# Two full attentions of a four-layer kernel: scores computed twice, the second time with keys on partitions

## The diff under test

Both full attentions use a new phase that works on four heads (a quad) at a time. For each quad it makes the scores with queries on partitions, only to find the least of each row (32 "units" of one head and query tile); the leasts are split into two bf16 numbers, turned by TensorE and written as extra rows of the query operand. Then scores are made again with keys on partitions ("columns": 128 keys by 512 queries of one head, a "step" being one key tile and query half for the four heads), so that exp's result is already the moving operand of the product with v. v has a column of ones, which gives the row sum; the division comes after the product, on the small output. In l0a the bias that depends on distance is added by VectorE to the columns near the diagonal only (the rest takes a constant as exp's bias). Units of the next quad are interleaved with the columns of this one. The end phase turns the output and uses one 128-row product instead of four.

```diff
         def split(eng, n):
             eng.wait_ge(full_ready[n], BANKS)
-            source = full[n][:].rearrange("p (t n) -> p t n", n=P)
-            if n == 0 and buckets is not None:
-                source = source[:, :, ::-1]
-            by_tile = [x[:].rearrange("p (t n) -> p t n", n=P) for x in (part[n][0], rest[n])]
-            eng.tensor_copy(by_tile[0], source).then_inc(parts_ready[n], 1)
+            source = full[n][:, ::-1] if n == 0 and buckets is not None else full[n][:]
+            eng.tensor_copy(part[n][0][:], source).then_inc(parts_ready[n], 1)
             eng.wait_ge(parts_ready[n], 1)
-            eng.tensor_tensor(by_tile[1], source, by_tile[0], ALU.subtract)
+            eng.tensor_tensor(rest[n][:], source, part[n][0][:], ALU.subtract)
             eng.drain()
...
-                sp.wait_ge(vec_ready, 4)
-                sp.dma_start(vec_dram, vec[:]).then_inc(stored, 16)
+                sp.wait_ge(above_ready, 1)
+                sp.dma_start(vec_dram, above[:]).then_inc(stored, 16)
...
+                dve.tensor_scalar(above[:], vec[:], vec[:, 2 * L - 1:2 * L], None, ALU.subtract).then_inc(above_ready, 1)
...
+Q4 = 4
+FAR = 6 * P
+NEAR = 2 * P
+AUG, K_ROWS = 64, 72
+def column_attention_phase(nc, S, name, heads, causal, operands, v_sb, O, w_out, bias_rows=None):
+    D = E // heads
+    QUADS, HALVES = heads // Q4, L // BANK
+    PER = BANK // P
+    steps = [(hf, kt) for hf in range(HALVES) for kt in range(PER * (hf + 1) if causal else NT)]
+    units = [(hf, qt, hh) for hf in range(HALVES) for qt in range(PER * hf, PER * hf + PER) for hh in range(Q4)]
+    NS, NU = len(steps), len(units)
+    OPS, BIASES, PT = 3, 2, 3
...
+    def far_cols(i):
+        hf, kt = steps[i]
+        return min(BANK, max(0, FAR - P * kt - BANK * hf))
+    def near_cols(i):
+        hf, kt = steps[i]
+        return (far_cols(i), min(BANK, max(0, FAR + NEAR - P * kt - BANK * hf))) if bias_rows is not None else (0, 0)
...
+    unit_end = spread()
...
+        v = sb("v", [P, NT, heads, D + 1])
...
+        def _(sp):
+            sp.wait_ge(zeroed, 1)
+            for b in range(OPS * Q4):
+                sp.dma_start(kT[b][NP3 * D:AUG, :], zero[NP3 * D:AUG, :]).then_inc(k_zeroed, 16)
+            for g in range(QUADS):
+                for hh in range(Q4):
+                    h, b = Q4 * g + hh, op_slot(g, hh)
+                    if g >= OPS:
+                        sp.wait_ge(columns, column_use(step_of(g - OPS + 1, 0) - 1, hh) + 1)
+                    for dst, dram in ((qT[b], operands[0]), (kT[b], operands[1])):
+                        for j in range(NP3):
+                            sp.dma_start(dst[j * D:(j + 1) * D, :], dram[j, h * D:(h + 1) * D, :]).then_inc(qk_ready[b], 16)
+                    sp.dma_start(qT[b][NP3 * D:K_ROWS, :], zero[NP3 * D:K_ROWS, :]).then_inc(qk_ready[b], 16)
+                    if bias_rows is not None:
+                        if g >= BIASES:
+                            sp.wait_ge(lows, (g - BIASES + 1) * NU)
+                            sp.wait_ge(far_ready, Q4 * (g - BIASES) + hh + 1)
+                        row = bias_rows[h, :]
+                        sp.dma_start(bias[bias_slot(g, hh)][:], bass.AP(row.tensor, row.offset, [[1, P], [1, BIAS_COLS]])).then_inc(bias_ready[bias_slot(g, hh)], 16)
+                        if g >= OPS:
+                            sp.wait_ge(near_added, nears_before[step_of(g - OPS + 1, 0)])
+                        sp.dma_start(near[b][:], bass.AP(row.tensor, row.offset + FAR, [[1, P], [1, NEAR]])).then_inc(near_ready[b], 16)
...
+            pool.memset(v[:], 1.0)
+            pool.drain()
+            pool.tensor_copy(v[:, :, :, 0:D], v_sb[:].rearrange("p t (h d) -> p t h d", d=D)).then_inc(v_ready, 1)
...
+                for hf in range(HALVES):
+                    pool.wait_ge(row_copied, HALVES * g + hf + 1)
+                    cols = slice(hf * BANK, (hf + 1) * BANK)
+                    for hh in range(1, Q4):
+                        pool.tensor_copy(qT[op_slot(g, hh)][AUG:K_ROWS, cols], qT[op_slot(g, 0)][AUG:K_ROWS, cols]).then_inc(rows_done, 1)
...
+                if use >= 2:
+                    pe.wait_ge(lows, use - 1)
+                for j in range(0, unit_keys(k), BANK):
+                    m = min(BANK, unit_keys(k) - j)
+                    mm = pe.matmul(ps[:, 2 * (use % 2) + j // BANK, 0:m], qT[b][0:K_ROWS, qt * P:(qt + 1) * P], kT[b][0:K_ROWS, j:j + m], start=True, stop=True)
+                mm.then_inc(scored, 1)
...
+            def column(g, i, hh):
+                hf, kt = steps[i]
+                n, b, a = step_of(g, i), op_slot(g, hh), first_col(i)
+                use = column_use(n, hh)
+                if kt == 0:
+                    pe.wait_ge(row_copied, HALVES * g + hf + 1)
+                    if hh:
+                        pe.wait_ge(rows_done, (Q4 - 1) * (HALVES * g + hf) + hh)
+                if use >= 2:
+                    pe.wait_ge(p_ready, use - 1)
+                out, diagonal = ps[:, 4 + use % 2, :], causal and kt // PER == hf
+                mm = pe.matmul(out[:, a:BANK], kT[b][0:K_ROWS, kt * P:(kt + 1) * P], qT[b][0:K_ROWS, hf * BANK + a:(hf + 1) * BANK], start=True, stop=not diagonal)
+                if diagonal:
+                    mm = pe.matmul(out[:, a:a + P], ident_b[:], after_b[:], start=False, stop=True)
+                mm.then_inc(columns, 1)
...
+                for hh in range(Q4):
+                    pe.wait_ge(p_ready, column_use(n, hh) + 1)
+                    mm = pe.matmul(ps[hh * 32:hh * 32 + D + 1, 6, a:BANK], v[:, kt, Q4 * g + hh, :], pT[n % PT][:, hh, a:BANK],
+                                   start=(kt == 0), stop=(i == last_step[hf]))
+                mm.then_inc(multiplied, 1)
...
+            def turn_rows(g, hf):
+                pe.wait_ge(rows_ready, HALVES * g + hf + 1)
+                misc_free("rows", g, hf)
+                for j in range(PER):
+                    mm = pe.matmul(ps[AUG:K_ROWS, 7, j * P:(j + 1) * P], rows[:, g % 2, PER * hf + j, :, :].rearrange("p h s -> p (h s)"), S.ident[:], start=True, stop=True)
+                mm.then_inc(rows_turned, 1)
+            def turn_out(g, hf):
+                pe.wait_ge(u_ready, HALVES * g + hf + 1)
+                misc_free("out", g, hf)
+                for j in range(PER):
+                    mm = pe.transpose(ps[:, 7, j * P:(j + 1) * P], U[:, hf, j * P:(j + 1) * P], S.ident[:])
+                mm.then_inc(u_turned, 1)
+            for k in range(NU):
+                unit(0, k)
+            for g, hf in rows_before:
+                turn_rows(g, hf)
+            for n in range(QUADS * NS + 2):
+                g, i = divmod(n, NS)
+                if g < QUADS:
+                    begin, end = (unit_end[i - 1] if i else 0), unit_end[i]
+                    ks = list(range(begin, end)) if g + 1 < QUADS else []
+                    for hh in range(Q4):
+                        column(g, i, hh)
+                        for k in ks[hh * len(ks) // Q4:(hh + 1) * len(ks) // Q4]:
+                            unit(g + 1, k)
+                if 1 <= n <= QUADS * NS:
+                    product(n - 1)
+                for x in rows_at.get(n, []):
+                    turn_rows(*x)
+                for x in out_at.get(n, []):
+                    turn_out(*x)
...
+            def exp(n, hh):
+                g, i = divmod(n, NS)
+                h, use, a, mid = Q4 * g + hh, column_use(n, hh), first_col(i), far_cols(i) if bias_rows is not None else 0
+                nb, ne = near_cols(i)
+                if n >= PT:
+                    act.wait_ge(multiplied, n - PT + 1)
+                act.wait_ge(columns, use + 1)
+                source, to = ps[:, 4 + use % 2, :], pT[n % PT][:, hh, :]
+                if ne > nb:
+                    act.wait_ge(near_added, nears_before[n] + hh + 1)
+                if mid:
+                    act.wait_ge(far_ready, h + 1)
+                    last = act.activation(to[:, 0:mid], source[:, 0:mid], ACT.Exp, bias=far[:, h:h + 1], scale=-1.0)
+                if mid < BANK:
+                    last = act.activation(to[:, max(a, mid):BANK], source[:, max(a, mid):BANK], ACT.Exp, scale=-1.0)
+                last.then_inc(p_ready, 1)
+            def copy_rows(g, hf):
+                act.wait_ge(rows_turned, HALVES * g + hf + 1)
+                act.activation(qT[op_slot(g, 0)][AUG:K_ROWS, hf * BANK:(hf + 1) * BANK], ps[AUG:K_ROWS, 7, :], ACT.Copy).then_inc(row_copied, 1)
+            def copy_out(g, hf):
+                act.wait_ge(multiplied, step_of(g, last_step[hf]) + 1)
+                if g:
+                    act.wait_ge(u_turned, HALVES * (g - 1) + hf + 1)
+                act.activation(U[:, hf, :], ps[:, 6, :], ACT.Copy).then_inc(u_ready, 1)
...
+                add = S.mask[:, L - m:L] if bias_rows is None else bias[bias_slot(g, hh)][:, P * qt:P * qt + L]
+                dve.wait_ge(scored, use + 1)
+                if use >= 2:
```

(95 more changed lines are left out.)

168 lines of the change are left out of this document (added).

## What the kernel has to compute

```python
def _L0_attn_ref(x, wq, bq, wk, bk, wv, bv, wo, bo, rel_bias):
    ...
    scores = jnp.einsum('bhqd,bhkd->bhqk', q, k) / np.sqrt(HEAD_DIM)
    ctx = jnp.arange(Lx, dtype=jnp.int32)
    relative = ctx[None, :] - ctx[:, None]
    bucket_ids = relative_position_bucket(relative)
    bias = rel_bias[bucket_ids]
    bias = jnp.transpose(bias, (2, 0, 1))
    attn = jax.nn.softmax(scores + bias[None], axis=-1)
    out = jnp.einsum('bhqk,bhkd->bhqd', attn, v)
    out = out.transpose(0, 2, 1, 3).reshape(Bx, Lx, C)
    return jnp.einsum('blc,dc->bld', out, wo) + bo
...
def _L1_attn_ref(x, Wq, Wk, Wv, Wo):
    ...
    scores = jnp.einsum('bhqd,bhkd->bhqk', q, k) / jnp.sqrt(jnp.float32(HS))
    causal = jnp.tril(jnp.ones((SL, SL), dtype=bool))
    scores = jnp.where(causal, scores, jnp.float32(-jnp.inf))
    attn = jax.nn.softmax(scores, axis=-1)
    out = jnp.einsum('bhqk,bhkd->bhqd', attn, v)
    out = out.transpose(0, 2, 1, 3).reshape(BS, SL, ED)
    return out @ Wo
...
x = _layernorm(x + _L0_attn_ref(x, ...), axis=-1)
x = _layernorm(x + _L0_ffn_ref(x, ...), axis=-1)
x = _layernorm(x + _L1_attn_ref(x, ...), axis=-1)
...
```

## Baseline

| | before |
|---|---|
| median of 3 runs, us | 3291.7 |
| lowest and highest, us | 3269.86, 3421.09 |
| span of the profiled execution, slowest core, us | 3237.9 |
| spans of the 8 cores, us | 3222.7 to 3237.9 |
| mean granted TensorE clock of the cores | 0.887 to 0.893 |
| busy: PE, DVE, ACT, POOL | 81%, 66%, 60%, 26% |
| l0a attention phase, from first matmul to last product, us | 47.9 to 344.6 |
| l1a attention phase, the same, us | 779.8 to 985.4 |

### One profiled run, no edit

One profiled execution on the slowest core, in us unless ns is written; L12 is line 12 of the kernel. 1 busy time (PEld: TensorE's weight loads), 2 busy tenths in 40 slices (PEclk: granted clock), 3 DMA queues, 4 the chain that ended last, 5 costly groups with the idle time before them and its releaser, 6 DMA issues. The chain is left out here.

```text
span 3237.9 us, 53443 instructions; the slowest of 8 cores (3222.7 to 3237.9 us)
## 1 busy us (share of the span) xinstructions
PE 2608.9 (81%) x17024; PEld 1827.9 (56%) x17024; DVE 2130.9 (66%) x6060; ACT 1951.3 (60%) x4650; POOL 828.3 (26%) x797
## 2 busy tenths in 40 slices
PE   6999587874995234699999999979448989989896
PEld 3555366662554122366666666656336777777775
DVE  4999477665993999267777777622335666666664
ACT  4999376753881232267777777623216777777773
POOL 1000245421000488100000000000035555555550
PEclk7999799996996666589999999989658999999997
DMA  3222100001000122211011101010020000000000
GB/s 99 68 67 63 64 1 1 1 1 52 17 20 18 39 78 78 54 28 28 16 28 28 29 14 35 1 53 1 17 78 2 27 28 13 23 15 27 8 1 4
DMA packets 77087, 99.27 MB, mean 31 GB/s; under 512 B 11181, under 2 KB 60890, under 8 KB 75610
## 3 DMA queue, kind: packets, MB, share of 16 engines
q1 hardware_dynamic: 76554, 95.33, 10.2%
q0 software_dynamic: 256, 0.52, 0.1%
HBM read 70.73 MB, written 25.10 MB: 30 GB/s over the span
## 5 line engine op out<-in xcount | busy, mean ns | idle before, releaser
L578 PE MATMUL l2a_att_ps<-l2a_att_kT,l2a_att_qT 68*128 68x512 f32 (+3 forms) x1536 | 579.3, 517 | 18.2 <-DMA l2a_att_kT<-l2a_k_node 18.2
L578 PEld LDWEIGHTS l2a_att_ps<-l2a_att_kT,l2a_att_qT 68*128 68x128 f32 x1536 | 275.1, 199 | 232.5 <-issue 202.0
L652 ACT ACTIVATE l2a_att_other<-l2a_att_ps 128x512 f32<-128x512 f32 (+3 forms) x384 | 184.7, 490 | 243.6 <-PE l2a_att_ps L578 243.6
L713 DVE TENSOR_TENSOR l2a_att_s<-l2a_att_ps,l2a_att_other 128x512 f32<-128x512 f32 (+3 forms) x384 | 208.5, 555 | 155.4 <-ACT l2a_att_other L652 151.9
L718 DVE CUSTOM_DVE_ANT_0 l2a_att_s<-l2a_att_s,mask 128x128 f32<-128x128 f32 (+7 forms) x256 | 194.2, 759 | 34.8 <-issue 1.4
L1285 DVE CUSTOM_DVE_ANT_0 l3f_layers_s<-l3f_layers_ps,l3f_layers_mask 128x160 f32<-128x160 f32 x384 | 108.8, 321 | 145.8 <-PE l3f_layers_ps L1127 139.5
L641 ACT ACTIVATE l2a_att_s<-l2a_att_s,l2a_att_least 128x128 f32<-128x128 f32 (+7 forms) x256 | 197.8, 773 | 0.0
L548 POOL COPY l2a_att_weight<-l2a_weight 128x16 f32<-128x16 f32 x16 | 10.6, 665 | 691.6 <-PE l2a_att_ps L609 691.5
L1247 ACT ACTIVATE l3f_layers_s<-l3f_layers_s,l3f_layers_low 128x160 f32<-128x160 f32 x384 | 160.3, 418 | 16.0 <-DVE l3f_layers_low L1285 14.5
L1076 PE MATMUL l3f_layers_ps<-l3f_layers_wqkv,l3f_layers_hT 128*128 128x512 f32 x288 | 157.2, 687 | 14.8 <-DMA l3f_layers_wqkv<-in_L_ffn_Wqkv 14.1
L1148 PE MATMUL l3f_layers_ps<-l3f_layers_v,l3f_layers_pT 128*128 128x64 f32 x768 | 142.5, 268 | 31.6 <-ACT l3f_layers_pT L1261 30.3
(11 more groups left out here) (531 smaller groups left out, 6819.2 us busy)
## 6 DMA issues: line engine op xcount, KB each, us to landing
l0a_att_bias<-l0a_vec SPq DMA_DIRECT2D x16, 960.0 KB
l3f_layers_wqkv<-in_L_ffn_Wqkv SPq DMA_DIRECT2D x6, 1536.0 KB, 6.6
l2a_q<-l2a_route_q_stage SPq DMA_DIRECT2D x8, 1024.0 KB, 5.3
l2a_k<-l2a_route_k_stage SPq DMA_DIRECT2D x8, 1024.0 KB, 5.3
l2a_att_qT<-l2a_q SPq DMA_DIRECT2D x16, 512.0 KB
l2a_att_kT<-l2a_k SPq DMA_DIRECT2D x16, 512.0 KB
l2f_w<-in_L_ffn_W SPq DMA_DIRECT2D x2, 2048.0 KB
l3f_layers_wo<-in_L_ffn_Wo SPq DMA_DIRECT2D x6, 512.0 KB, 4.3
```

Source lines behind the costliest of these rows:

```text
L578: mm = pe.matmul(banks[:, c, 0:w], qT[b][0:K, at:at + P], kT[b][0:K, c * L + k0:c * L + k0 + w], start=True, stop=True)
L652: act.activation(other[:, use % 2, 0:w], unit_banks(use)[:, 1, 0:w], ACT.Copy).then_inc(other_ready, 1)
L713: dve.tensor_tensor(x[:, k0:k0 + w], banks[:, 0, 0:w], other[:, use % 2, 0:w], ALU.min).then_inc(unit_read, 1)
```

## Expected

It took VectorE and ScalarE to bound l0a's attention, VectorE with TensorE close behind l1a's. l0a about unchanged, l1a 35 to 40 us saved, projections and ends 0 to -3: about -35, giving 3258 us, range 3190 to 3335.

## Timing with the edit

Run time went up by 3.2%.

| | before | after |
|---|---|---|
| median, us (4 runs each) | 3280.8 | 3350.4 |
| ratio after / before | | 1.032, 95% interval 1.027 to 1.036 |
| span of the profiled execution, slowest core, us | 3237.9 | 3351.6 |
| mean granted TensorE clock of the cores | 0.887 to 0.893 | 0.838 to 0.847 |
| first attention: first matmul to end, us | 47.9 to 344.6 | 52.3 to 447.1 |

The change made the kernel slower by 3.2%. (Some executions of any kernel here are disturbed and take some per cent longer, and the ratios leave them out, so they aren't the quotients of the medians.) The two profiled spans differ by 113.7 us: the first attention ends 102.5 us later, 11 us more are lost until the second one's first matmul, 6 us in it, and 5.5 us come back behind it.

The account below looks back on a forecast made before the run.

Parts of the forecast that it names:

- The step that failed, first attention: l0a, three quads of columns: 55 us of VectorE each, 60 with waits, 180 us in all.
- The wait term: l0a, two-bank ring of columns: waits take a quad from 55 us of VectorE to 60.
- The direction of the sum: l0a as a whole: the cost is in the ends, so the phase ends about where it did.
- The step missed by most: l1a, its three quads before the last: 31 us each, within 166 us against 205.
- The stated way to slower: Products with v: 512-column products block one another's groups, 3.7 us, kernel near 3370 us; slower had chance 0.13.

## Afterwards

### Why the prediction was wrong

The forecast was 3258 us, 3190 to 3335, no more than 2% either way in the likeliest case. Measured were 3350 us, 3.2% slower.

**Main cause.** In the first attention a score matmul, the bias addition near the diagonal (VectorE), exp (ScalarE) and the freeing of one of only two PSUM banks form one loop, and its length, not the load of any one engine, sets the time. TensorE stands idle in it (1.30 us in a 4.28 us step at one place), its granted clock falls from 1.00 before to 0.74 and 0.53 on the slowest core, and at half clock a 512-column matmul takes 606 instead of 389 ns, so that the next step is longer again. The largest part that could be separated is the additions. Leaving them out, with TensorE's work unchanged, took the attention's main part, from the first matmul of the second scores to the last sums, from 313 to 256 us and the clock from 0.75 to 0.96. That is 57 of the 91 us by which this attention ends later (median of the cores), and the kernel went from 1.032 to 1.018 times the time of before. Making additions of at least the same length on a scratch tile, with exp not waiting for them, gave 258 us: not VectorE's load counts, but the place. With one-column additions of 0.17 us and every wait kept it took 294 us: two thirds of the 57 us stay with the way around.

Queueing on VectorE behind the 1.22 us passes that find the row leasts of the next quad is a smaller part. The Trainium skill, "TensorE: Matmul & The Clock Gate", section "Architectural detail: the array is 16× 32×32, not 1× 128×128", states that VectorE's queue is strictly first in, first out. By that rule an addition can't overtake a pass ahead of it, and the trace agrees (L1608 makes score columns, L1735 is the pass, L1761 the addition, L1685 exp):

```profile
162.00 0.88 PE L1608 MATMUL l0a_att_ps<-l0a_att_qT,l0a_att_kT 72*128 72x512 bf16 x2
162.17 1.22 DVE L1735 CUSTOM_DVE_ANT_0 l0a_att_dump<-l0a_att_ps,l0a_att_bias 128x1024 f32<-128x1024 f32 x1 [0.51 <-PE l0a_att_ps L1593]
...
163.32 0.49 DVE L1761 TENSOR_TENSOR l0a_att_ps<-l0a_att_ps,l0a_att_near 128x128 f32<-128x128 f32 x2
...
163.73 1.09 ACT L1685 ACTIVATE l0a_att_pT<-l0a_att_ps 128x512 f32<-128x512 f32 x2 [1.29 <-DVE l0a_att_ps L1761]
```

The first of these two columns had ended at 162.39 and its addition began 0.93 us later, as the pass ended. But most additions didn't wait so: the median one began 0.11 us after its column's end, and the delays of the first three quads add up to 16 us in a core, at most.

**The step that failed, first attention.** The prediction took the length of a quad from VectorE's durations, 55 us, and added 5 us "with waits in the two-bank ring"; the matmuls it counted at full clock. VectorE's load was right: 159 us in three quads, 53 each. The wait term and the clock were not:

- A quad took 83 us instead of 60, so that about 30 us of waits stand where 5 were forecast. At full clock a step with additions took 4.52 us in the mean, and 3.79 with the additions left out; the forecast's 60 us for 16 steps are 3.75. Even without any addition three quads took 198 us against 180 forecast, the last 54 against 48, though VectorE was then busy only 121 of 195 us. The ring is a chain across three engines, and the length of a chain isn't the load of its busiest engine plus a tenth.
- The clock was not in the sum at all. A clock of 1.00 in the profile of before belonged to a TensorE busy 257 of 265 us. The change takes its transposes away and makes it wait for others. Steps took 4.1 to 4.5 us at full clock and about 6.0 at half. The Trainium skill, "TensorE: Matmul & The Clock Gate", "Part 1: The HAM clock gate", under "What's actually happening", says that "the default state is throttled, and activity releases the throttle". The trace agrees with it at its ends: 1.00 under the dense work before, 0.50 while the first quad's row leasts were found alone and TensorE waited for loads. The share of idle time alone doesn't tell the level: the last quad of the second attention ran at 1.00 with TensorE busy 24 of 32 us, that of the first at 0.53 with 60 of 72.

Together: three quads took 249 us (median of the cores) against 180, the last 69 against 48. These are 90 us, where the first attention ends 91 us later in the median of the cores.

**First attention, what was right.** The units of the first quad alone, with the loading of four heads, were put at 24 + 41 us behind the first matmul of before (47.9), and some turning; in the trace they ran from 52.3 to 123.3 us, so the first column came 2 to 10 us later than forecast. VectorE's pass (1.22 us), the addition (0.43 and 0.30) and exp (0.59 for 512 columns, 0.69 where it takes the constant bias of the far keys) had about the forecast durations. The direction of the sum, that a serial start and end eat the saved work, was right; it was only half of the story.

**Second attention.** Forecast were 166 us instead of 205; it took 211 from its first matmul, which itself came 11 us later, so 222, and with this half of the change alone the kernel measured 1.002 times the kernel before (1.000 to 1.004). The start took 61 us by the same count against 46 forecast, the last quad 32 against 27. The step missed by most: three quads took 131 us against 93, 3.6 us a step against 2.6. Its timeline at full clock shows the period:

```profile
1057.58 1.05 PE L1624 MATMUL l1a_att_ps<-l1a_att_pT,l1a_att_v 128*9 128x512 f32 x8
...
1059.10 2.29 ACT L1685 ACTIVATE l1a_att_pT<-l1a_att_ps 128x512 f32<-128x512 f32 x4 [1.13 <-PE l1a_att_ps L1610]
...
1061.00 1.04 PE L1624 MATMUL l1a_att_ps<-l1a_att_pT,l1a_att_v 128*9 128x512 f32 x8
```

Four exps of 2.29 us together and an idle 1.13 us while TensorE makes the product and the next column: 3.42 us, exactly the distance of the products. The forecast had counted the 2.29 and little more. With the product moved between the second and third column the period was 3.36 us: the wait moved, since two banks never let ScalarE run ahead. A part of the 11 us lost before this attention is in the trace too: 12 loads of zeros are issued ahead of the operands, 7.37 us, and only then the first head's.

```profile
877.72 7.37 SPq L1529 DMA_DIRECT2D l1a_att_kT<-l1a_att_zero  x12
...
885.14 2.90 SPq L1537 DMA_DIRECT2D l1a_att_qT<-l1a_q_parts  x6
```

**The stated way to slower** was the wrong one. It supposed that the four 512-column products would block one another and take 3.7 us (scaled straight from its row, 1.09 us for eight records of 128 columns, it would be 4.4). They overlap: eight records, none shorter than 0.59 us, took 1.05 us together at full clock and 1.90 at half. The Trainium skill, "TensorEngine Tiling (Array Packing)", "Tiling Modes", describes four tiles of 128x32 that work independently, and the trace agrees with these 1.05 us. The time came out near this rival's 3370 us by another road.

**What stays open.** That the low clock follows from TensorE's gaps is shown in one direction: take the gaps away and it rises. The other test, more matmuls in the gaps, raised the clock from 0.75 to 0.80 and 0.58 to 0.70 but cost more than it gave (ratio 1.058), because TensorE stands in the chain itself. How much a full clock with the additions in place would give back is therefore only estimated, at 0.85 of the 5.48 us that a step with additions took, about 23 us over the 27 such steps of a core's first three quads. Of the 35 us that the first attention still loses without additions no single part was run by itself, and the kernel is still 1.8% slower there. A third bank for the second scores, which might let TensorE run ahead in the loop, wasn't tried. Nor is it separated whether the last 19 us of the additions (one column against whole ones) are their length or their traffic with PSUM.

### What to carry to other kernels

When a change turns one long job into a ring of short ones across three engines, sum the round trip through the ring's buffers, not the busiest engine, and look also at what else stands in each engine's queue between two links. Take the clock of before only where TensorE stays as dense as it was; where it will wait for others, cost its work at the half clock too, and see whether the step then closes on it. What an operation costs depends on its place: the same additions (14 us a quad by their durations) cost 2 us in all beside the loop and 57 within it, and still 38 when cut to 0.17 us each.

### What the runs showed of the hardware that was not expected

- The granted clock changed from step to step within one loop: the far steps of the first attention, which have no additions, took 4.06 us in the median at full clock and 6.20 at half, and TensorE was busy 86% of l0a's quads by the records while its clock was 0.74. A busy share measured at half clock hides that the engine would have idled at full clock (there 2.7 to 3.6 of 4.06 to 4.28 us).
- Repeating the units' matmuls, 0.43 us of array time per unit, made far steps 0.67 us and near steps 0.32 us longer at full clock, and raised the clock by only 0.05 in the first three quads and by 0.12 in the last.
- Four f32 products with 9 output columns each, in four groups of 32 output partitions, ran two passes of 512 columns in 1.05 us together.
